# First attention, gated stage, quantised stage and repetitions of a two-layer decoder woven into one program of slots

### What is the reference?

```python
x = ln(x + L0_attn(x))          # 16 heads, alibi, causal, softmax(q k) v, then Wp + bp
x = ln(x + L0_gated(x, ctx))    # 8 heads, below
x = ln(x + L0_ffn(x))           # clip(round(x / s), -127, 127) * s @ (ternary - 1).T + bias
x = ln(x + L1_attn(x))          # 16 heads; softmax(q k) v three times, each fed with the last context
x = ln(x + L1_cross(x, ctx))    # 16 heads, keys and values from ctx
x = ln(x + L1_experts(x))       # 8 experts, top 2

def L0_gated(q, ctx):           # k = v = ctx
    ig = cat(q, k, v) @ Wi + bi ;  fg = cat(q, k, v) @ Wf + bf
    cs = cumsum(log_sigmoid(fg))
    log_D = where(tril, cs[t] - cs[s] + ig[s], -inf) ;  m = max(log_D)
    C = (q . k / 4) * exp(log_D - m)
    h = C / (max(|sum(C)|, exp(-m)) + 1e-6) @ v
    return per_head_layernorm(h) * w
```

### What does the change do?

One loop over 180 slots replaces the two attention programs and the two stages between them. A slot holds at most one attention step, at most one tile of the gated stage (slots 14 to 45), and items. The items of the gated stage (mx, mpre, mcum, ma, mv, mm) and of the quantised stage (fx, fo, tern) now also go through psX, in the same fixed order. Chunk c of the first attention is given out at slot 4c + 7, its gated items at 4c + 9 to 4c + 13, its gated tiles at 4c + 14 to 4c + 17, its heads and sums at 4c + 19 to 4c + 23, its quantised items at 4c + 24 and 4c + 25. The repetitions begin at slot 32. An attention step and a gated tile in one slot use psS, psT and psV by turns, with a wait at each change of hands. The first attention has two key and value slots in place of four; the two others hold buffers of the gated and of the quantised stage, are zeroed again by GpSimd after the last quantised item, and serve the second attention from its third chunk on. The normalised residual is written over the residual, and GpSimd's copy of it is gone in those two stages. The items of the third and fourth chunk of the second attention move from positions 6 to 15 of its first unit to positions 18 to 27. The 66 writes of a filler to DRAM are issued in slots 4 to 35.

```diff
+BEHIND = {"out": 7, "mx": 9, "mpre": 10, "mcum": 11, "ma": 12, "mv": 13, "mm": 13, "fx": 24, "fo": 25}
+KEYS_AT, ML0, HEADS_AT, SUM_AT, MOMENTS_AT = 11, 14, 19, 20, 22
...
+def slot_of(gc):
+    return gc % 2 if gc < NCH else gc % HELD
...
+    for n in range(N_MID + 28):
+        new = n // TPC + 1
+        here = {0: ("x", "ma", "ctx", "fx"), 1: ("k", "fo", "mv", "mm", "mx"), 2: ("v", "q", "mpre"), 3: ("mcum", "out")}[n % TPC]
...
-    unit(n, [(0, "x", a + 1), (0, "k", a + 1), (1, "v", a + 1), (2, "q", a + 1), (5, "bias", x),
-             (6, "x", a + 2), (7, "k", a + 2), (8, "v", a + 2), (9, "q", a + 2),
-             (12, "x", a + 3), (13, "k", a + 3), (14, "v", a + 3), (15, "q", a + 3), (23, "out", a)])
+    unit(n, [(-16, "tern", 0), (-4, "x", a), (-3, "k", a), (-2, "v", a), (-2, "q", a),
+             (0, "x", a + 1), (1, "k", a + 1), (2, "v", a + 1), (3, "q", a + 1), (5, "bias", x),
+             (18, "x", a + 2), (20, "q", a + 2), (23, "k", a + 2), (23, "out", a), (23, "x", a + 3), (24, "v", a + 2),
+             (25, "k", a + 3), (26, "v", a + 3), (27, "q", a + 3)])
...
+def halves(n):
+    k = (len(ITEMS[n]) + 1) // 2
+    return ITEMS[n][:k], ITEMS[n][k:]
...
             # TensorE: score(n), the attention's scores into psS
                 need(pe, A["copied"], n)
+                need(pe, M["prod"], within(n - ML0, 0, NT))
             # turn(n)
                 need(pe, A["prob"], n)
+                need(pe, M["decay"], within(n + LAG_T - ML0, 0, NT))
             # mix(n)
                 need(pe, A["ctx_done"], n)
+                need(pe, M["ctx_done"], within(n + LAG_M - 1 - ML0, 0, NT))
             # ml_logits(n), ml_score(n), ml_mix(n)
+                pe.wait_ge(A["prob"], n + ML0 - LAG_T + 1)
+                pe.wait_ge(A["copied"], n + ML0 + 1)
+                pe.wait_ge(A["ctx_done"], n + ML0 + 1 - LAG_M + 1)
...
+            for n in range(N_LAST):               # TensorE
+                if n < N_END:
+                    score(n)
+                if 0 <= n - LAG_T < N_END:
+                    turn(n - LAG_T)
+                if 0 <= n - LAG_M < N_END:
+                    mix(n - LAG_M)
+                first, rest = halves(n)
+                for ph, gc in first:
+                    item(ph, gc)
+                if 0 <= n - ML0 < NT:
+                    ml_logits(n - ML0)
+                if 0 <= n - 1 - ML0 < NT:
+                    ml_mix(n - 1 - ML0)
+                if 0 <= n - ML0 < NT:
+                    ml_score(n - ML0)
+                for ph, gc in rest:
+                    item(ph, gc)
...
+            for n in range(N_LAST):               # VectorE
+                if n < N_END:
+                    peak(n)
+                if 0 <= n - LAG_M < N_END:
+                    context(n - LAG_M)
+                first, rest = halves(n)
...
+                for ph, gc in first:
+                    item(ph, gc)
+                if 0 <= n - ML0 < NT:
+                    product(n - ML0)
+                for ph, gc in rest:
+                    item(ph, gc)
...
+                c = chunk_at(n, HEADS_AT)
+                if c is not None:
+                    ml_norm(c, c % 2)
+                    ml_heads(c, c % 2)
+                c = chunk_at(n, MOMENTS_AT)
+                if c is not None:
+                    ml_moments(c)
```

More of the change, by code:

```diff
@@ L66, in need, with within @@
     eng.wait_ge(sem, value)
-def of_parity(c, u, each):
-    return c * (each // 2) + (each - u * (each // 2))
+def within(n, lo, hi):
+    return max(lo, min(n, hi))
 def spread(ap, shape):
@@ L90, in link @@
         self.eng.wait_ge(self.sem, self.base + self.n)
[L93 to L122, removed]
 class Stage:
@@ L397, in ctx_of @@
             return ctxT[:, c * CW:(c + 1) * CW]
-        ctx_raw = [vm[:, i, :, :, :].rearrange("p t j k -> p (t j k)")[:, 0:CW] for i in range(2)]
+        ctx_raw = [kv[:, i * CW:(i + 1) * CW] for i in range(2)]
         w_first = sem("w_first")
@@ L509, in _ @@
                 g.memset(ap, 0.0).then_inc(zeroed, 1)
-            for ap in (held[HELD + 2], held[HELD + 3], gT[:, :], afold):
+            for ap in (gT[:, :], afold):
                 g.memset(ap, 0.0).then_inc(zeroed_rest, 1)
@@ L579, in shift, with ff_keep, zero_again @@
                                     ALU.subtract).then_inc(A["shifted"], 1)
[L581 to L604, removed]
+            def ff_keep(c):
+                g.wait_ge(A["mix_full"], MIX["fx", c] + 1)
+                part = xres[:, bass.ts(c, TPC), :]
+                g.tensor_tensor(part, part, spread(ffw[:, 0:P].unsqueeze(1), [P, TPC, P]), ALU.add).then_inc(F["x_kept"], 1)
+            def zero_again():
+                g.wait_ge(A["mix_free"], MIX["fo", NCH - 1] + 1)
+                for ap in (held[HELD + 2], held[HELD + 3]):
+                    g.memset(ap, 0.0).then_inc(zeroed_rest, 1)
             def send(c, k):
@@ L633, in ml_finish @@
[L633 to L650, removed]
@@ L651, in _ @@
-            attention(1)
+                g.tensor_tensor(part, h3, part, ALU.add).then_inc(M["summed"], 1)
+            for ph, gc in FIRST_ITEMS:
+                if ph == "x":
+                    keep_item(gc)
+            for n in range(N_LAST):
+                if n < N_END:
+                    shift(n)
+                for ph, gc in (ITEMS[n - 1] if n else ()):
+                    if ph == "out":
+                        rstd_item(gc)
+                    elif ph == "fo":
+                        rstd_of(gc, F["stat"], F["rstd"])
+                for ph, gc in ITEMS[n]:
+                    if ph == "x":
+                        keep_item(gc)
+                    elif ph == "fx":
+                        ff_keep(gc)
+                c = chunk_at(n, MOMENTS_AT + 1)
+                if c is not None:
+                    rstd_of(c, M["stat"], M["rstd"])
+                c = chunk_at(n, SUM_AT)
+                if c is not None:
+                    ml_scale(c)
+                c = chunk_at(n, SUM_AT + 1)
+                if c is not None:
+                    ml_sum(c)
+                for gc, k in SENDS.get(n, ()):
+                    send(gc - 2 * NCH, k)
+                if n == 3:
+                    later_weights()
+                    values_place()
+                if n == N_MID + 22:
+                    zero_again()
@@ L926, in ff_body @@
-            def ff_body(c, u, more):
-                pe.wait_ge(F["quant"], c + 1)
-                need(pe, F["taken"], c)
-                for t in range(TPC):
-                    mm = pe.matmul(psV[:, t * P:(t + 1) * P], xT[:, u, t * P:(t + 1) * P], ffT[:, :], start=True, stop=True)
-                mm.then_inc(F["out"], 1)
-                if more:
-                    ff_turn(c + 1, 1 - u)
-            over_chunks(pe, None, (0, 0), lambda: ff_turn(0, 0), ff_body)
-            attention(1)
+            for ph, gc in FIRST_ITEMS:
+                item(ph, gc)
@@ L998, in item @@
                     return
-                if ph in ("out", "bias", "gl") or st.first and ph == "q" or si == 1 and ph == "v":
+                if ph == "mpre":
+                    act.wait_ge(M["gate_abs"], c + 1)
+                    act.activation(flog, fabs, ACT.Exp).then_inc(M["gate_exp"], 1)
+                    act.wait_ge(M["gate_exp"], c + 1)
+                    act.activation(flog, flog, ACT.Ln, bias=1.0).then_inc(M["gate_ln"], 1)
+                    return
+                if ph == "mm":
+                    act.wait_ge(M["nm"], c + 1)
+                    act.activation(enm[c % 2], enm[c % 2], ACT.Exp).then_inc(M["enm"], 1)
+                    return
+                if ph in ("out", "bias", "gl", "mcum", "ma", "tern", "fx", "fo") or st.first and ph == "q" or si == 1 and ph == "v":
                     return
                 if ph == "k":
-                    if gc >= HELD:
+                    if before_in_slot(gc) is not None:
                         act.wait_ge(A["score"], LAST[before_in_slot(gc)] + 1)
+                    if gc in (NCH + 2, NCH + 3):
+                        act.wait_ge(zeroed_rest, N_AGAIN)
                     if st.first:
@@ L1014, in item @@
                     ins = act.copy(ctx_of(c), psX[:, :])
+                elif ph == "mx":
+                    ins = act.copy(mxT[:, c % 2, :], psX[:, :])
+                elif ph == "mv":
+                    if c < 2:
+                        act.wait_ge(M["ones"], 3)
+                    src = psX[:, :].rearrange("p (t b j d) -> p t b j d", t=TPC, b=2, j=4)
+                    for h2 in range(2):
+                        rows = slice(h2 * SEQ, (h2 + 1) * SEQ)
+                        for b in range(2):
+                            o = h2 * 32 + b * 16
+                            ins = act.copy(vm[rows, c % 2, :, :, o:o + 16], src[rows, :, b, :, :])
                 elif ph == "v":
@@ L1089, in ml_keys @@
                 ins.then_inc(M["k_up"], 1)
-            attention(0)
-            ml_keys(0, 0)
             def ml_decay(n):
```

(53 more changed lines are left out.)

428 lines of the change are left out of this document (122 added, 306 removed).

### Where does the old version spend its time?

One profiled execution on the slowest core, in us unless ns is written; L12 is line 12 of the kernel. 1 busy time (PEld: TensorE's weight loads), 2 busy tenths in 40 slices (PEclk: granted clock), 3 DMA queues, 4 the chain that ended last, 5 costly groups with the idle time before them and its releaser, 6 DMA issues.

```text
span 1298.3 us, 39378 instructions
## 1 busy us (share of the span) xinstructions
PE 1052.0 (81%) x16327; PEld 748.1 (58%) x16327; DVE 794.3 (61%) x2013; ACT 598.5 (46%) x888; POOL 641.5 (49%) x595
## 2 busy tenths in 40 slices
PE   5889888878888546999988998998998732999990
PEld 2555566655565433666656665665666531888870
DVE  2556573444544585677778877788777842544445
ACT  4565643233333102666756656565657410444434
POOL 4455440233333453565656667675857433344443
PEclk9899976555555555999999989999999955999995
DMA  7010001111211100000000000000000201211117
GB/s 208 18 36 19 3 2 67 66 67 75 83 67 73 51 1 1 3 3 4 3 4 11 11 7 15 7 16 5 17 9 13 89 25 39 60 59 57 57 35 194
DMA packets 47302, 51.21 MB, mean 39 GB/s; under 512 B 5556, under 2 KB 35765, under 8 KB 46790
## 3 DMA queue, kind: packets, MB, share of 16 engines
q1 hardware_dynamic: 33304, 22.66, 6.2%
q10 hardware_dynamic: 9504, 17.58, 3.6%
q0 software_dynamic: 4320, 8.47, 1.9%
HBM read 20.55 MB, written 28.58 MB: 38 GB/s over the span
## 4 chain that ended last, share of the span: by engine, by line
PE 54%; DVE 21%; ACT 10%; issue 7%; POOL 6%; DMA 1%; SPq 0%; ACTq 0%; POOLq 0%; DVEq 0%
PE psS L950 7%; PE psT L777 6%; PE psS L767 5%; PE psV L792 4%; DVE small L1298 4%; PE psV L964 4%; POOL sS L578 3%; PE psX L731 3%; PE psV L896 3%; PE psT L867 3%; ACT sS L1037 3%; PE psV L798 3%; DVE rec L1304 3%; PE psS L754 2%; PE psX L679 2%
## 5 line engine op out<-in xcount | busy, mean ns | idle before, releaser
L578 POOL TENSOR_TENSOR sS<-sS,small 128x512 f32<-128x512 f32 x320 | 327.4, 1046 | 269.2 <-DVE small L1298 268.3
L1298 DVE TENSOR_REDUCE small<-sS 128x16 f32<-128x1024 f32 x160 | 194.7, 1217 | 147.4 <-ACT sS L1037 146.9
L1037 ACT COPY sS<-psS 128x1024 f32<-128x1024 f32 x160 | 162.4, 1015 | 155.2 <-PE psS L767 154.9
L777 PE MATMUL psT<-cst,sS 128*128 128x128 f32 x1280 | 181.0, 286 | 0.7 <-ACT PT L1042 0.7
L777 PEld LDWEIGHTS psT<-cst,sS 128*128 128x128 f32 x1280 | 142.8, 145 | 63.6 <-issue 55.7
L1042 ACT ACTIVATE PT<-psT 128x1024 f32<-128x1024 f32 x160 | 165.0, 1031 | 10.9 <-PE psT L777 10.9
L1304 DVE RECIPROCAL rec<-psV 128x128 f32<-128x128 f32 x160 | 151.8, 949 | 8.9 <-PE psV L798 8.3
L792 PE MATMUL psV<-PT,kv 128*32 128x64 f32 x5120 | 106.9, 225 | 19.6 <-DVE q L1305 15.0
L657 POOL DMA_INDIRECT yg<-kv x71 | 69.0, 972 | 106.4 <-DVE kv L1532 104.5
L767 PE MATMUL psS<-kv,q 32*64 32x256 f32 x2560 | 114.7, 415 | 2.9 <-ACT q L1031 1.9
L792 PEld LDWEIGHTS psV<-PT,kv 128*32 128x32 f32 x5120 | 81.6, 111 | 48.3 <-issue 36.2
(11 more groups left out here) (200 smaller groups left out, 1746.6 us busy)
## 6 DMA issues: line engine op xcount, KB each, us to landing
xg<-filler ACTq DMA_DIRECT2D x66, 260.0 KB, 2.4
kv<-xg SPq DMA_DIRECT2D x71, 65.0 KB
kv<-in_w_e SPq DMA_DIRECT2D x1, 2736.0 KB, 10.4
xs<-in_x SPq DMA_DIRECT2D x8, 256.0 KB, 2.8
vm<-in_ctx SPq DMA_DIRECT2D x8, 256.0 KB, 3.2
ctxT<-yg SPq DMA_DIRECT2D x8, 256.0 KB, 4.5
sS<-yg SPq DMA_DIRECT2D x8, 256.0 KB, 5.1
out<-xres SPq DMA_DIRECT2D x8, 256.0 KB, 2.8
```

The costliest lines, as they stand in the source:

```text
L578: g.tensor_tensor(p, p, spread(rmax[n % 3][:, 8 * h:8 * h + 8].unsqueeze(2), [P, 8, SEQ]), ALU.subtract).then_inc(A["shifted"], 1)
L777: mm = pe.transpose(psT[:, j * P:(j + 1) * P], sS[:, n % 4, j * P:(j + 1) * P], ident)
L1037: act.copy(sS[:, n % 4, :].rearrange("p (i k) -> p i k", i=ROWS), sS_bank[:, :, 0:256]).then_inc(A["copied"], 1)
L1298: dve.tensor_reduce(rmax[n % 3], sS[:, n % 4, :].rearrange("p (h k) -> p h k", h=16), AX.X, ALU.max).then_inc(A["peak"], 1)
```

### How long did it take before?

| what | value |
|---|---|
| time, median of 3 | 1314.69 us (1299.13 to 1314.99) |
| time of the profiled execution | 1300.62 us |
| its span | 1298.3 us |
| mean granted TensorE clock | 0.835 |
| TensorE matmul busy | 1052.0 us (81%) |
| VectorE busy | 794.3 us (61%) |
| ScalarE busy | 598.5 us (46%) |
| GpSimd busy | 641.5 us (49%) |

### What was predicted before the run?

It took the first attention as TensorE-bound and woven slots as two nearly full engines sharing the score bank, 10 us each. Span 1298.3 - 329 + 180 = 1149 us, some 1155 us as a time, between 1105 and 1205 us.

### Faster or slower?

Change in run time: +2.7%.

The woven kernel takes 1333.07 us (median of four runs, 1324.37 to 1336.0) against 1306.91 us before (1292.77 to 1314.99): ratio 1.0273, 95% interval 1.0199 to 1.0348. It is slower; 1155 us were forecast. The ratio is taken over the runs in the fast state and is not the quotient of the two medians, which is 1.0200; as its interval begins at 1.0199, that the kernel is slower is clear, and that it is slower by over 2% is not quite.

A forecast was written before the change was run, and what follows sets the result against it.

The forecast's parts named there:

- the two stages and the refill, 329 us: Gated and quantised stages and the repetitions' refill: 319 us removed, plus some 10 us of the first attention's drain.
- its later steps and the experts would keep their pace: After the woven slots: the repetitions and the experts were forecast to run at the same pace as before.
- The two busy sums behind the forecast slot: Slots 14 to 45, per slot: TensorE 3.5 + 0.5 + 4.4 = 8.4 us; VectorE 3.2 + 3.4 + 1.6 = 8.2 us.
- a woven slot of 10 us: Slots 14 to 45: estimated 10 us each, against 5.04 us for 18 slots and 4.1 us for 14, adding 89 + 83 us.
- 1.6 us for the bank they share: Slots 14 to 45: two nearly full engines pass the shared score bank back and forth; 8.4 us becomes an estimated 10 us.
- The prediction's reading of the first attention: First attention before the change: bound by TensorE, 88% busy at full clock, 24 tile steps of 5.04 us in 120.9 us.
- the hand-over of the shared score bank: Woven slots: gated scores (4.1 us a chunk at half speed) and their 690 ns product stand between two attention scores.
- The prediction let the weave begin with slot 14: The stages' work was forecast to move into slots 14 to 45; added slot time was counted for those slots.
- Steps 46 to 60 were given 61 us: Behind slot 45: 53.0 us before the change, with 8 us forecast for the quantised stage's tail.
- TensorE was counted at full clock: Slots 14 to 45: gated work measured at clock 0.56 was turned to full clock, 3.5 us of TensorE a slot.
- The prediction's strongest way to end slower: Woven slots: waits halve the clock, TensorE 15.5 us or more, a slot 17.5 us, about 1395 us; chance of slower 0.02.
- the forecast span of 1149 us: Whole kernel's profiled span: 1298.3 - 329 + 180 = 1149 us, some 1155 us as a time.

### Why was the prediction wrong?

**What held.** That the two stages and the refill, 329 us, would go: the second attention's first step began at 373 us in place of 515 us. That its later steps and the experts would keep their pace: from the second attention's 30th step on 400.6 us against 401.1 us, and 273.9 against 273.7 us for the rest. The two busy sums behind the forecast slot were also near: 7.9 us of VectorE (8.2 forecast) and, taken at full clock, 7.9 us of TensorE (8.4 forecast).

**The step that failed: a woven slot of 10 us.** A slot here is one pass of the woven loop, with one attention step, at most one gated tile, and the items, which are the per-chunk projections that share one bank. The forecast for it was the larger of two sums of busy time (TensorE 8.4 us, VectorE 8.2 us) with 1.6 us for the bank they share. Such a sum supposes that one engine works under the other. The slots took 13.0 us, with TensorE busy 74% and VectorE 60%: 96 us too little over 32 slots. The overlap is what it had wrong, and not the work. The prediction's reading of the first attention, bound by TensorE because that is busy 88%, was already of this kind: on its chain of waits TensorE has 59 of 120.9 us and ScalarE 37.

**Main cause.** In the woven slots the engines take turns. Scores, items and read-outs stand in one fixed order in in-order queues, each kind with one bank or one set of banks and no second buffer, so what a slot costs is the sum of the steps along the chain of waits, of which TensorE has 223.5 us and VectorE 139.2 us in slots 14 to 45. The weave put eight more items a chunk (six gated, two quantised) and the gated chunk work into that order. Three numbers show it. Leaving out 35 us of VectorE work, on an engine that was 60% busy, took the kernel from 1333.07 to 1297.92 us, one for one in the medians (29 us in the traced slots, with 36 us less of VectorE's busy time). Leaving out every gated tile, 73 us of TensorE's work and all their bank hand-overs, took it only to 1272.81 us, and the slots from 13.0 to 11.5 us; so neither the tiles' matmuls nor the hand-over of the shared score bank, which the prediction had named, is the main part, though the granted clock fell from 0.82 to 0.73 with the tiles gone and hides some of their price. And with the tiles out, moving nothing but the next slot's scores and their copy ahead of half the items gave another 48 us (1224.42 us); the clock rose to 0.79 with it, so part of this may be the clock. The same move with the tiles in cost 16 us, as the scores then wait for VectorE to give their bank back, 37.6 us in slots 14 to 45 in place of 11.5 us. The Trainium skill, "PSUM — Partial Sum Buffer", section "Engine vs sequencer instructions", says that the queues of ScalarE, VectorE and GpSimd are strict FIFO; the trace agrees: an attention context that was ready at 247.5 us was read at 254.4 us, behind 9.2 us of another chunk's work.

**The slots ahead of the gated tiles.** The prediction let the weave begin with slot 14, where the first tile is. Its items begin with slot 9: slots 9 to 13 took 51.0 us where the same steps took 27.2 us, 24 us that were not in the sum, and the slots before them 5 us. In these last the trace has two things on the chain that were not there before, GpSimd with 3.1 us (the kernel before had none) and ScalarE issuing writes of the filler with 1.0 us; no run took them out. In slots 14 to 45 ScalarE issues such writes for 19 us in all, and they have under 1 us of the chain.

**The slots behind.** Steps 46 to 60 were given 61 us and took 108.7 us. The last quantised items and the late keys, values and queries of the third and fourth chunk lie there; zeroing the lent buffers again has 4 to 6 us of it (1326.7 us without, steps 55 and 56 18.3 for 24.4 us). No run took the other 42 us apart. By the trace engines stand one behind the other there too, and GpSimd is one of them: it has nothing on the chain of slots 14 to 45 and 31 of 109 us here, where its queue holds 5.7 us for one operation of the gated heads (L562) and 3.6 us for the zeroing ahead of the subtraction of the row maxima.

**The clock.** TensorE was counted at full clock and had 0.82 in slots 14 to 45. On its 223.5 us of the chain that is some 40 us of the 96 us, an estimate (223.5 x 0.18). 768 added matmuls raised the clock to 0.85 only and the time to 1356.68 us, so the clock's own price stays open. The prediction's strongest way to end slower had the waits bring the clock down to half in the woven slots, for 1395 us. That was right in part: the clock was at the lower of its two levels in stretches (granted clock 0.50 from 330.7 to 341.1 us, 1.00 from 216.2 to 226.6 us), and not all through. By the estimate above the clock has less than half of what the slots 14 to 45 missed.

**The sum.** 5 + 24 + 96 + 48 = 173 us on top of the forecast span of 1149 us give the measured span of 1322.2 us.

**What stays open.** Without tiles and with the better order a slot still takes 10.5 us, with VectorE busy 68% and TensorE 63% at 0.79 of the clock. That it is items and chunk work in turns is argued from the trace: TensorE waits 61.8 us there until VectorE empties the items' bank in one of the gated items, against 27.3 us in the woven kernel. Handing the value bank over in the other order made the kernel slower (1353.13 us), moving half the chunk work one slot earlier or giving psX, the bank of the items, back earlier gave 10 and 8 us in the median and nothing in the traced slots, which are compared with a trace 9 us under the woven kernel's median, so both stay undecided.

### What carries over to other kernels?

Before stages are woven into one program, add up the round trips of one slot in queue order (fill, empty, next fill, by their durations) and not only the busy time of the fullest engine: here two engines at 74 and 60% busy set the pace together, as the steps of one stood between those of the other. Once-a-chunk work that stood ahead of the read-out that frees a single bank was paid nearly in full (36 us of work, 29 to 35 us of time); and a woven stage costs from its first item on and not from its first tile. An order that helps in slots without a shared bank can hurt in those with one (19 us gained, 45 us lost by the same edit), so it is to be chosen slot by slot.

### What did the runs show of the hardware that was not expected?

VectorE's scan over 32 x 128 elements takes 0.41 us each time before and 0.71 to 0.99 us in the woven kernel (median 0.98):

```profile
L1367 DVE TENSOR_TENSOR_SCAN gT<-cst,gT x8: 411/411/413, 190.6 to 406.5; 32x128 f32<-32x128 f32 x8
```

```profile
L1238 DVE TENSOR_TENSOR_SCAN gT<-cst,gT x8: 707/982/986, 102.9 to 482.4; 32x128 f32<-32x128 f32 x8
```

What runs beside it now is GpSimd's subtraction of the row maxima (timeline of the woven kernel):

```profile
201.07 2.04 POOL L530 TENSOR_TENSOR sS<-sS,small 128x512 f32<-128x512 f32 x2 [15.48 <-DVE small L1196]
202.40 0.98 DVE L1238 TENSOR_TENSOR_SCAN gT<-cst,gT 32x128 f32<-32x128 f32 x1
```

Here the scan ends 0.27 us behind GpSimd's subtraction. Over the woven kernel, the one without part of VectorE's chunk work and the one without the gated tiles (24 scans), the 20 that began during a subtraction ended 0.27 to 0.30 us behind its end, and the four that did not took 0.41 us.

The Trainium skill, "SBUF — State Buffer", section "SBUF: two separate sides", says that a VectorE operation with two SBUF inputs and a GpSimd operation that reads SBUF exclude each other from a shared pair of ports. The trace agrees for the subtraction. It does not for another GpSimd operation with SBUF inputs: before the change six scans began in the middle of it and took 0.41 us all the same.

```profile
250.68 5.42 POOL L628 TENSOR_TENSOR small<-small,cst 128x32 f32<-128x32 f32 x1 [20.37 <-DVE small L1414]
252.99 0.41 DVE L1367 TENSOR_TENSOR_SCAN gT<-cst,gT 32x128 f32<-32x128 f32 x1
```

In the woven kernel the longer scans cost 2 x 0.30 + 6 x 0.57 = 4.0 us in all; scans have 6.7 us of the chain of slots 14 to 45.
